# Ones by GpSimd, and a run of constant products at TensorE's start, in a hybrid Mamba and attention block

**Profile.** How to read it: one execution, slowest core, us unless ns; L and a number is a source line. 1 busy time by engine, 2 the same in 40 slices (tenths; PEclk the granted TensorE clock), 3 DMA queues, 4 the chain that set the end, 5 groups by cost and what they waited for, 6 DMA issues and landing times. The chain is left out here.

```text
span 329.3 us, 4245 instructions; the slowest of 8 cores (323.5 to 329.3 us)
## 1 busy us (share of the span) xinstructions
PE 272.7 (83%) x1420; PEld 188.1 (57%) x1420; DVE 256.6 (78%) x397; ACT 187.0 (57%) x434; POOL 224.7 (68%) x135
## 2 busy tenths in 40 slices
PE   2995377966988899787779969979768998999995
PEld 1331223433544456446548658969446787789793
DVE  4445999999689989999965389893648999789532
ACT  2479889989596897375133753226057014616563
POOL 2304468774898999999954988915742983689395
PEclk9997599979799999999999986999959999999999
DMA  5903003211222131220000000000000000000002
GB/s 130 248 2 108 25 32 84 77 64 32 76 85 100 61 86 48 64 82 17 0 0 2 1 0 2 0 0 3 0 0 2 0 0 3 0 3 0 3 0 64
DMA packets 8341, 12.37 MB, mean 38 GB/s; under 512 B 950, under 2 KB 3638, under 8 KB 8192
## 3 DMA queue, kind: packets, MB, share of 16 engines
q1 hardware_dynamic: 8320, 12.11, 12.2%
HBM read 11.52 MB, written 0.59 MB: 37 GB/s over the span
## 5 line engine op out<-in xcount | busy, mean ns | idle before, releaser
L650 POOL TENSOR_TENSOR weighed<-hs,c_sb 128x1024 f32<-128x1024 f32 x32 | 76.9, 2412 | 17.3 <-DVE hs L845 10.6
L1248 PE MATMUL bank<-q_arena,early 128*128 128x128 f32 (+2 forms) x446 | 85.0, 344 | 3.8 <-POOL q_arena L546 2.3
L845 DVE TENSOR_TENSOR_SCAN hs<-d_a,bank 128x1024 f32<-128x1024 f32 x32 | 72.7, 2280 | 4.9 <-PE bank L1371 2.2
L1248 PEld LDWEIGHTS bank<-q_arena,early 128*128 128x128 f32 x446 | 63.3, 195 | 17.3 <-issue 6.0
L1248 PE MATMUL bank<-weighed,early 128*128 128x512 f32 x116 | 58.0, 628 | 7.7 <-POOL weighed L650 5.7
L1124 ACT ACTIVATE d_a<-q_arena,middle 128x511 f32<-128x511 f32 x64 | 42.2, 711 | 20.7 <-DVE hs L845 20.7
L1248 PEld LDWEIGHTS bank<-late,q_arena 128*128 128x128 f32 x388 | 48.1, 197 | 6.1 <-issue 2.1
L1248 PE MATMUL bank<-late,q_arena 128*128 128x128 f32 (+1 forms) x388 | 50.0, 281 | 1.6 <-DVE q_arena L891 1.2
L1248 PEld LDWEIGHTS bank<-weighed,early 128*128 128x128 f32 x116 | 20.7, 193 | 29.1 <-issue 18.3
L692 POOL TENSOR_TENSOR q_arena<-q_arena 128x512 f32<-128x512 f32 x22 | 27.9, 1269 | 8.4 <-DVE q_arena L1010 6.3
L1142 ACT ACTIVATE b_u<-q_arena 128x256 f32<-128x256 f32 x80 | 33.2, 494 | 0.0
(11 more groups left out here) (165 smaller groups left out, 405.1 us busy)
## 6 DMA issues: line engine op xcount, KB each, us to landing
c_sb<-c_rows SPq DMA_DIRECT2D x32, 256.0 KB, 3.1
late<-in_late SPq DMA_DIRECT2D x1, 1061.0 KB
q_xin<-in_x SPq DMA_DIRECT2D x2, 256.0 KB, 5.8
out<-q_xa SPq DMA_DIRECT2D x4, 128.0 KB, 1.9
rows<-in_rows SPq DMA_DIRECT2D x1, 336.0 KB, 9.4
early<-in_early SPq DMA_DIRECT2D x1, 325.0 KB, 4.7
middle<-in_middle SPq DMA_DIRECT2D x1, 273.0 KB, 7.0
conv_in_w<-in_conv_w SPq DMA_DIRECT2D x1, 256.0 KB, 6.8
```

The source lines that it names most:

```text
L650: pool.tensor_tensor(weighed[:, k % 2, :, :], hs[:, k % 2, :, :], c_sb[:, k % C_SLOTS, None, :].broadcast_to([P, HALVES, TOK]), ALU.mult) \
L845: dve.tensor_tensor_scan(hs[:, k % 2, :, :].rearrange("p h t -> p (h t)"), d_a[:, k % 2, :, :].rearrange("p h t -> p (h t)"), input_of(g). ...
L1248: return pe.matmul(out, lhsT, rhs, start=start, stop=stop)
```

**Timings so far.**

- time, median of 3: 330.95 us (330.88 to 332.02)
- profiled execution: 331.16 us
- its span on the slowest core (3): 329.3 us
- spans of the eight cores: 323.5 to 329.3 us
- mean granted TensorE clock, by core: 0.943 to 0.958
- busy: PE, DVE, ACT, POOL: 272.7, 256.6, 187.0, 224.7 us
- loads of x, issue to landing: 3.2 us (sequence 0, issued at 0.72), 8.3 us (sequence 1, issued at 3.68)
- constants of VectorE (0.48 us for 512 columns): 0.80 to 4.53 us
- GpSimd, first step of its plan: 6.04 us

**Reference program.**

```python
x = x + _mamba_forward(_layernorm(x), ...)   # then ffn, linear attention, ffn

xz = jnp.einsum('btd,ed->bte', x, in_proj_w)
xi, z = jnp.split(xz, 2, axis=-1)
xc = silu(causal_depthwise_conv(xi, conv_w) + conv_b)      # four taps
dt_lo, Bp, Cp = jnp.split(jnp.einsum('bti,ei->bte', xc, x_proj_w), ...)
dt = jax.nn.softplus(jnp.einsum('btr,ir->bti', dt_lo, dt_proj_w) + dt_proj_b)
h = exp(dt * A) * h + dt * B * x             # scan over 512 tokens, 16 states
y = (sum(h * C) + Dp * xc) * silu(z)
```

**Modification.** GpSimd sets the rows of ones of `dt_lo` and `latT` (32x512 and 1x512, for both sequences), VectorE sets `ones` before all other constants. TensorE waits at first only for `ones` and begins with 26 products of `ones` with itself (96x128 by 96x512, bf16), in place of two fp32 products that needed `early`; only then does it wait for `early`, for VectorE's other constants and for GpSimd's. ScalarE's copy into `dt_lo` waits for GpSimd's count.

```diff
--- before.py
+++ after.py
@@ -597,6 +597,11 @@
             pool.memset(poly_bias[:, 0:1], SHIFTS[0] * LEAD ** 0.5)
             pool.memset(poly_bias[:, 1:2], SHIFTS[1]).then_inc(s_pool_const.sem, 1)
             pool.wait_ge(s_pool_const.sem, 1)
+            for s in seqs:
+                pool.memset(s.dt_lo[96:P, :], 1.0)
+                ins = pool.memset(s.latT[LAT:LAT + 1, :], 1.0)
+            ins.then_inc(s_pool_const.sem, 1)
+            pool.wait_ge(s_pool_const.sem, 2)
 
             def rsqrt(s, norm, at):
 
@@ -697,12 +702,12 @@
         @block.vector
         def _(dve):
 
+            dve.memset(ones[:, :], 1.0).then_inc(s_ones.sem, 1)
             for s in seqs:
                 dve.memset(s.m_nT[:, 0:CONV - 1], 0.0)
-                dve.memset(s.dt_lo[96:P, :], 1.0)
-                dve.memset(s.latT[LAT:LAT + 1, :], 1.0)
             for h in range(HALVES):
-                dve.memset(d_a[:, :, h, 0:1], 0.0)
+                ins = dve.memset(d_a[:, :, h, 0:1], 0.0)
+            ins.then_inc(s_ones.sem, 1)
             for s in seqs:
                 for n, eps in enumerate((LN_EPS, RMS_EPS, RMS_EPS * LN_EPS / (1.0 + RMS_EPS))):
                     dve.memset(s.mv[:, :, 2 + n:3 + n], eps)
@@ -710,7 +715,6 @@
             dve.memset(minus_rest[0:32, :], 0.0)
             dve.memset(minus_rest[32:64, :], -1.0)
             dve.memset(minus_rest[64:96, :], -1.0)
-            dve.memset(ones[:, :], 1.0).then_inc(s_ones.sem, 1)
 
             def taps(b):
 
@@ -1086,7 +1090,7 @@
                     act.activation(s.z_t[:, h, :], bank[:, s.z_bank[h], :], ACT.Tanh, scale=0.5).then_inc(s_zt.sem, 1)
                 if step == "dt_low":
                     act.wait_ge(s_xp.sem, s_xp.at(b))
-                    act.wait_ge(s_ones.sem, 1)
+                    act.wait_ge(s_pool_const.sem, 2)
                     act.activation(s.dt_lo[96:96 + RANK, :], bank[96:96 + RANK, s.xp_bank, :], ACT.Copy) \
                         .then_inc(s_dtl.sem, 1)
                 if step == "bc":
@@ -1241,7 +1245,6 @@
 
         @block.tensor
         def _(pe):
-            pe.wait_ge(s_early.sem, 16)
             pe.wait_ge(s_ones.sem, 1)
 
             def mm(out, lhsT, rhs, start=True, stop=True):
@@ -1264,8 +1267,11 @@
                 mm(bank[:, b, :], ones[:, 0:P], row[name][:, None, :].broadcast_to([96, TILES, D]), start, False)
 
 
-            for _ in range(2):
-                mm(bank[:, bx_bank, :], ident, in_w[:, 0:TOK])
+            for _ in range(26):
+                mm(bank[:, bx_bank, :], ones[:, 0:P], ones[:, :])
+            pe.wait_ge(s_early.sem, 16)
+            pe.wait_ge(s_ones.sem, 2)
+            pe.wait_ge(s_pool_const.sem, 2)
 
             def mamba(b, s, step, k):
                 low, high = s.low, s.high
```

**Outcome.** Run time stayed within half a per cent, down by 0.38%.

The changed kernel took 330.22 us (median of 20 runs, 329.46 to 333.96) and the kernel before 331.99 us (median of 20, 330.88 to 333.57); the ratio is 0.9962, with a 95% interval of 0.9946 to 0.9978. By the ratio that is 1.26 us less (0.0038 of 331.99); the two medians differ by 1.77 us. The forecast was 2.55 us less (328.4 against 330.95), and a gain of more than 0.5% had the larger chance, 0.62; the ratio lies within 0.5%, which had 0.29.

A forecast was written before the change was run, and what follows sets the result against it. TensorE bounds the dependent chain of the first 20 us; 4.3 us on ten records and 0.4 on the turn, less up to 1.5, limited by sequence 1's normalization to 2.5 to 3, some off for clock: 328.4 us, range 326.3 to 331.3.

The forecast's parts named there:

- the slow first convolution: TensorE, sequence 0: weight loads every 0.86 us until 17.79 us, then 0.43; six convolution records save 0.43 us each.
- The tanh behind the convolution: ScalarE, at 19.95 us: could start 3 to 4 us earlier; behind sequence 1's normalization, 2.5 to 3 us counted.
- the products run over: TensorE front: 26 products end between 9 and 11 us, normalized tiles ready at 9.24; up to 1.5 us lost.
- Taking four memsets from VectorE: VectorE front: four memsets of 0.48 us shed, but first moments also wait for x; 0.3 us at most.
- most of the gain reaches the end: From the tanh on all is chained to the scans; most of 2.5 to 3 us arrives, some off for the clock.
- The other side: Before z, x and dt projections: waiting TensorE falls to 1.2 GHz, eight to ten records cost 0.43 us more each; about 332.

The follow-up runs named there:

- the products alone: Changed kernel with ones first and the 26 products, but rows of ones set by VectorE again; ratio to the kernel before 1.0048, on a second chip 0.9976.
- a try with eight elsewhere: Changed kernel plus four unread products of ones ahead of each of the two dt products of sequence 1 (59 to 62 us); ratio to the kernel before 1.0077.

**Why the prediction was wrong by half, and where it was right.**

**The main cause.** TensorE's clock starts low, and the 26 early products raise it before the first convolution: on the slowest core their weight loads come every 0.43 us up to 7.39 us, and ten follow within 2.04 us from 7.80 us on. Before the change four of eight cores began that convolution with weight loads every 0.86 us, and the slowest core was one of these (first of the 32 scans at 40.1 us, span 329.3 us). With the products every core ran it at 0.43 us throughout, 48 of 48 in six profiles; with the constants moved as in the change, but without the products, two of eight cores were slow again (first scans at 40.6 and 40.3 us). The gain at the end is 1.26 us and not 2.55 because the time is that of the slowest core, and the other four cores had no slow convolution to lose: the slowest of them already took 327.8 us. Among cores with a mean granted clock of 0.93 or more, those that took 329 us or more fell from 43 of 142 and 40 of 206 (the kernel before, on two chips) to 4 of 156 and 2 of 80 (the changed kernel); with the products alone they were 4 of 62, with the constants alone 9 of 70. The ratios leave open how the 0.4% divides between the two: 0.9976 (0.9935 to 1.0018) for the products alone on one chip, beside 0.9961 for the whole change, 1.0048 on another, where 88 of 96 cores ran at the lower clock, and 0.9978 (0.9945 to 1.0011) for the constants alone.

**Right: the slow first convolution, and what removes it.** The forecast read the step from 0.86 to 0.43 us at 18 us as the clock's rise, with the same work, and said that products without a load would bring it forward. The tanh behind the convolution came 3.6 us earlier on the slowest core (3.3 us on the core that had been slowest before), where 3 to 4 were thought possible and 2.5 to 3 counted, since on ScalarE the normalization of sequence 1 stands before it. That limit is there: on all eight cores the tanh starts 1.5 to 1.6 us after this normalization begins, right behind it. Its start, 14.3 to 16.5 us in the first profile, was up to 18.9 us when the changed kernel was profiled a second time; there four cores started their first scan at 39.2 to 42.8 us in spite of the fast convolution. The Trainium skill says in "TensorE: Matmul & The Clock Gate", section "What's actually happening", that the low clock is the default, that activity releases it, and that its window runs freely, so the moment of the rise depends on where the first product falls in it; the eight cores of the kernel before agree, with one program and two outcomes: cores 2 and 6 both began TensorE's first product at 5.99 us, and core 2 ran the convolution at 0.43 us, core 6 at 0.86.

**Right: the products run over.** They were said to end at 9 to 11 us. On the eight cores the turn behind them started at 9.1 to 10.3 us, up to 1.8 us after the normalized tiles were ready (up to 1.5 were allowed for), and the faster convolution more than paid for it.

**Right in direction, small in weight: the constants.** Taking four memsets from VectorE was said to be worth 0.3 us at most. The normalization started 0.2 to 0.9 us earlier, at 6.7 to 7.4 us instead of 7.59, but then TensorE was still busy with the products, so the turn did not gain from it. GpSimd's four memsets of 0.52 us ended at 3.18 us and cost nothing, as forecast.

**Wrong: that most of the gain reaches the end.** The forecast held that from the tanh on all is chained to the scans, so that most of the 2.5 to 3 us would reach the end. This step followed one core. The time is that of the slowest of eight, and between the slowest core before and the slowest after, 3.2 us at the first scan (40.1 to 36.9 us) became 1.1 us at the last one (167.6 to 166.5). Four cores had the early start already in the kernel before, and had no 3 us to win: first scans at 37.1 to 38.0 us, spans of 323.5 to 327.8 us. One of them, with the first scan at 37.4 us, lost its lead in the scans and ended at 327.8 us. That core put the gain to be expected from this trace at 329.3 - 327.8 = 1.5 us; the measured one is 1.26 us. The trace before shows it: in the list of cores with their spans, and in the line of the scan on each of them.

**What sets the time after the change.** In its first profile the two slowest cores (327.7 and 327.4 us) started their first scan at 36.9 and 37.0 us, like the others, and their last one at 166.5 and 166.3 us, where the other six were at 161.5 to 163.7. From there to the end all eight need 161.0 to 161.6 us, so the spread is made in the scans. On both slow cores the granted clock fell to half at 62 us and, until 79 us, at 72 us, while on the fastest core (322.6 us) only the fall at 70 us occurred; one more core had both, the second ending at 76 us, and took 324.5 us. From first to last scan the fastest core took 125.1 us, the slowest 129.6 us. Most of the 4.5 us between them is lost on VectorE: behind the first fall GpSimd's products come later, two VectorE records of the softplus (128x512) run beside them, and these take 4.80 us together instead of 1.27. The same is on core 0 of the kernel before, the one that lost its lead (4.85 us; 129.4 us for the scans), on the other slow core of the changed kernel (4.86; 129.3), and on two cores with the constants alone (4.90 and 4.86; 129.5 and 129.4). No other core at full clock, in six profiles, took more than 3.5 us for the two records or more than 127.6 us for the scans. This is read from traces; no run removes the overlap alone. The kernel with 14 products of zeros in the idle time before 72 us had no core with it, and moved the fall to 77 us and later; its cores took 126.0 to 127.5 us for the scans. It was no faster as a whole (ratio 1.0008), since the products cost about 1 us on each core, and behind the scans three cores lost another 2.4 us. What the second fall costs by itself stays open.

**The other side, which came on some cores.** The forecast feared that TensorE, done earlier and then waiting, would fall to 1.2 GHz before the projections, at 0.43 us for each of eight to ten records, and gave 332 us for it. In the first profile of the changed kernel the granted clock stayed at 1.00 up to 24 us on all eight cores. In the second one it fell to half on three, for about 3 us from 19 to 20 us on, after TensorE had waited 2.8 to 4.7 us for the normalization of sequence 1. On one of them four records then took 2.93 us instead of 1.98. Two of the three ended at 326.5 and 326.7 us and so did not set the time; the third, whose load of x came latest and which also ran at a granted 0.81, was the slowest of its run (337.0 us), and how much of that is the fall is not known. So the mechanism is real, at about 1 us on the cores where it can be read.

**What to carry to other kernels.**

Where one program runs on eight cores and TensorE starts cold, look at the front of every core before costing a gain there: a saving that half of the cores already have is worth about the distance to the slowest of those that have it. Idle TensorE time before the first needed product can be filled with products of a constant, as long as they end near the time when the first real operands are ready. Products put in later cost time here: 14 of them in an idle stretch of the scans took about 1 us on each core and gave nothing at the end (ratio 1.0008, beside 0.9961 without them); a try with eight elsewhere ran mostly at a lower clock and shows nothing. And when cores of one program drift apart, look for records of VectorE and GpSimd that run beside each other on the slow cores and not on the fast ones.

**What the runs showed that was not expected.**

The granted clock is 1.00 in the records of the first 20 us even on cores where the convolution runs at half pace; the spacing of the weight loads (0.86 or 0.43 us) tells it, and the granted clock does only from the first fall on (0.50 from 30 to 40 us, before as after).

On two chips many cores ran at a granted 0.81 from about 16 us, when the first convolution ends, to past 130 us. In the kernel before, on one chip, the 90 cores below 0.93 had a median of 330.4 us and the other 142 one of 328.2 us. It takes cores two by two: in the 26 runs of the products alone no pair (0 and 1, 2 and 3, and so on) was split. In the profile of the kernel with the constants alone, cores 2 and 3 had it and their neighbours had not:

```profile
core 0: 328.7 us, clock 0.948
core 1: 327.4 us, clock 0.941
core 2: 332.3 us, clock 0.866
core 3: 331.3 us, clock 0.880
```

The page "TensorE: Matmul & The Clock Gate" of the Trainium skill, section "Seeing it yourself", knows a limit of 13/16, which is 0.81, but for a whole die; here it is a pair, and the measurement decides. The same place says that operands of all ones do not bring it on; it came here some 6 us after the last product of ones, at the end of the convolution, and it also came in kernels without them. With the products alone it held 88 of 96 cores on one chip and 50 of 112 on the other; with the whole change 16 of 96 on that other chip and 4 of 160 in its first 20 runs. The kernel before had it on 90 of 232 and 26 of 232 cores of these two chips. So it is most frequent with the products alone, and not clearly more frequent with the whole change than before; why was not found.
